# Two GNN layers on one core: the constants' loads move behind the first panel, and two operations of the degree chain move from GpSimd to VectorE

**Profile.** The page is one execution under the profiler, slowest core; times in us unless marked ns, Lnnn a source line. Parts: engine busy times, 40 slices in busy tenths (PEclk is TensorE's granted clock), DMA queues, the critical chain, the costliest instruction groups (busy, mean ns, idle before and its releaser), DMA issues.

```text
span 508.6 us, 5318 instructions
## 1 busy us (share of the span) xinstructions
PE 436.0 (86%) x1592; PEld 286.0 (56%) x1592; DVE 385.1 (76%) x501; ACT 203.8 (40%) x282; POOL 85.4 (17%) x106
## 2 busy tenths in 40 slices
PE   0016777989999999999999988999999999999992
PEld 0012334444444444455675776887878777787871
DVE  3869696959485393598877687979797979797972
ACT  1000000000000000331566668778787878787861
POOL 0030202010100200202134432030303030303031
PEclk9999596989999999999999998999999999999997
DMA  8999949497899678664554176458989898988200
GB/s 340 416 421 419 422 164 406 187 362 320 323 421 421 280 250 316 209 239 165 182 180 158 61 247 247 166 193 334 369 327 354 343 365 336 352 343 350 94 21 21
DMA packets 21763, 141.41 MB, mean 278 GB/s; under 512 B 2545, under 2 KB 2801, under 8 KB 5105
## 3 DMA queue, kind: packets, MB, share of 16 engines
q1 hardware_dynamic: 19872, 138.42, 69.3%
q10 hardware_dynamic: 1872, 2.77, 1.5%
HBM read 139.08 MB, written 2.10 MB: 278 GB/s over the span
## 4 chain that ended last, share of the span: by engine, by line
issue 39%; PE 22%; DVE 16%; POOL 14%; DMA 5%; ACT 1%; SPq 1%; POOLq 0%; DVEq 0%
PE bank L758 19%; DVE work L555 11%; POOL rstd L406 5%; DMA blocks<-adj_in 4%; POOL vareps L401 3%; POOL negmean L402 3%; POOL clamped L390 2%; PE bank L801 2%; POOL power L393 1%; DVE lo_a L569 1%; ACT feat L451 1%; DVE work L579 1%; DMA result_slots<-adj_in 1%; DVE scaled L592 1%; SPq L341 1%
## 5 line engine op out<-in xcount | busy, mean ns | idle before, releaser
L429 ACT ACTIVATE hi_a<-blocks 128x1024 fp32r<-128x1024 f32 x152 | 156.3, 1053 | 247.7 <-PE bank L758 205.9
L569 DVE TENSOR_TENSOR lo_a<-blocks,hi_a 128x1024 fp32r<-128x1024 f32 x152 | 180.3, 1216 | 42.3 <-ACT hi_a L429 41.3
L758 PE MATMUL bank<-blocks,scaled 128*128 128x512 f32 x272 | 126.1, 615 | 0.3 <-DVE rowsum L584 0.3
L758 PEld LDWEIGHTS bank<-blocks,scaled 128*128 128x128 f32 x272 | 53.2, 198 | 63.8 <-issue 62.9
L555 DVE TENSOR_TENSOR work<-work,blocks 128x2048 f32<-128x2048 f32 x34 | 77.9, 2290 | 2.7 <-DMA blocks<-adj_in 0.6
L773 PE MATMUL bank<-hi_a,hi_x 128*128 128x512 f32 x192 | 76.3, 398 | 3.8 <-DVE lo_a L569 3.8
L774 PE MATMUL bank<-lo_a,hi_x 128*128 128x512 f32 x192 | 75.5, 393 | 0.0
L775 PE MATMUL bank<-hi_a,lo_x 128*128 128x512 f32 x192 | 75.5, 393 | 0.0
L773 PE MATMUL bank<-hi_a,hi_y 128*128 128x512 f32 x112 | 47.2, 422 | 6.3 <-DVE lo_a L569 5.5
L390 POOL TENSOR_SCALAR clamped<-rowsum 128x4 f32<-128x4 f32 x8 | 14.8, 1850 | 211.0 <-DVE rowsum L584 211.0
L758 PE MATMUL bank<-result_slots,scaled 128*128 128x512 f32 x88 | 43.1, 636 | 7.7 <-DVE scaled L592 5.9
(11 more groups left out here) (66 smaller groups left out, 384.7 us busy)
## 6 DMA issues: line engine op xcount, KB each, us to landing
blocks<-adj_in SPq DMA_DIRECT2D x109, 1024.0 KB, 6.6
result_slots<-adj_in SPq DMA_DIRECT2D x12, 1024.0 KB, 7.6
staging_slots<-adj_in SPq DMA_DIRECT2D x9, 1024.0 KB, 16.6
feat<-x_in SPq DMA_DIRECT2D x8, 256.0 KB, 15.6
out<-work ACTq DMA_DIRECT2D x8, 256.0 KB, 2.0
b_sb<-b_in ACTq DMA_DIRECT2D x2, 256.0 KB, 11.5
w_sb<-w0t_in ACTq DMA_DIRECT2D x1, 64.0 KB, 5.3
w_sb<-w_in ACTq DMA_DIRECT2D x1, 64.0 KB, 7.5
```

The source lines that it names most:

```text
L429: nc.scalar.activation(hi_a[:, buf, :], slot_of(slot)[:, h * HALF:(h + 1) * HALF], ACT.Copy).then_inc(hi_ready, 1)
L569: nc.vector.tensor_tensor(lo_a[:, (2 * static + h) % NLO, :], slot_of(slot)[:, h * HALF:(h + 1) * HALF], hi_part, ALU.subtract).then_inc(l ...
L758: last = nc.tensor.matmul(bank[u.I][:, :], scaled[:, u.J, k * F:(k + 1) * F], slot_of(u.load.slot)[:, k * B:(k + 1) * B], start=opens(u.I) ...
```

**Old kernel.**

- timed runs: 510.95 to 511.48 us, median 511.1 us (3 runs)
- profiled execution's span: 508.6 us (the profile gives no other time for that execution)
- TensorE busy: 436.0 us (86%)
- VectorE busy: 385.1 us (76%)
- ScalarE busy: 203.8 us (40%)
- GpSimd busy: 85.4 us (17%)
- TensorE's mean granted clock: 0.967
- 0 to 60 us: TensorE 16.25 us, VectorE 41.39 us, GpSimd 7.89 us busy, DMA 403 GB/s
- 60 to 120 us: TensorE 52.09 us, VectorE 48.30 us, GpSimd 6.10 us busy, DMA 301 GB/s

**Reference program.**

```python
def _L0_gnn_ref(X, A, W, b):
    A_hat = A + jnp.eye(A.shape[0], dtype=A.dtype)
    deg = jnp.sum(A_hat, axis=1)
    d = jnp.where(deg > 0, jax.lax.rsqrt(deg), 0.0)
    A_norm = d[:, None] * A_hat * d[None, :]
    out = A_norm @ X
    return out @ W.T + b

def _L1_gnn_ref(x, adj, kernel, bias, beta):
    scale = jnp.reciprocal(jnp.sum(adj, axis=1) + beta)
    agg = adj @ x + beta[:, None] * x
    return scale[:, None] * agg @ kernel + bias

x = _layernorm(x + _L0_gnn_ref(x, adj, W0, b0), axis=-1)
x = _layernorm(x + _L1_gnn_ref(x, adj, kernel, bias, beta), axis=-1)
```

**Change tried.** The five loads of constants leave ScalarE's queue; SyncE issues them behind the loads of panel 0. TensorE's wait for them stands behind the stages of layer 0. The addition of 1 with the maximum, and the addition of 1 with the comparison, leave GpSimd; VectorE does them right behind its copy of `rowsum`. The power and the product stay on GpSimd.

```diff
@@ sync
                     load(l)
                     if n == NP - 3:
                         sync.dma_start(feat[:, LAST - t, :], x_v[LAST - t, :, :]).then_inc(x_in[t], 16)
+                if t == 0:
+                    for dst, src in ((b0_sb, b0), (w0_sb, w0t), (w1_sb, w1), (b1_sb, b1), (beta_sb, beta)):
+                        sync.dma_start(dst[:, :], src).then_inc(consts_in, 16)
@@ gpsimd
             for t in range(NP):
-                pool.wait_ge(rowsum_saved, t + 1)
+                pool.wait_ge(clamped_ready, t + 1)
                 cols = columns(LAST - t)
-                nc.gpsimd.tensor_scalar(clamped[:, :], rowsum[:, cols], 1.0, TINY, ALU.add, ALU.max).then_inc(pool_step, 1)
-                nc.gpsimd.tensor_scalar(positive[:, :], rowsum[:, cols], 1.0, 0.0, ALU.add, ALU.is_gt).then_inc(pool_step, 1)
-                pool.wait_ge(pool_step, 3 * t + 2)
                 nc.gpsimd.tensor_tensor(power[:, :], clamped[:, :], neg_half[:, :], ALU.pow).then_inc(pool_step, 1)
-                pool.wait_ge(pool_step, 3 * t + 3)
+                pool.wait_ge(pool_step, t + 1)
                 nc.gpsimd.tensor_tensor(dinv[:, cols], power[:, :], positive[:, :], ALU.mult).then_inc(dinv_ready, 1)
@@ scalar
-            for dst, src in ((w0_sb, w0t), (w1_sb, w1), (b0_sb, b0), (b1_sb, b1), (beta_sb, beta)):
-                act.dma_start(dst[:, :], src).then_inc(consts_in, 16)
             act.wait_ge(ident_done, 1)
@@ vector
             def save_rowsum(t):
                 vec.wait_ge(rowsum_ready, t + 1)
                 nc.vector.tensor_copy(rowsum[:, columns(LAST - t)], bank[LAST][:, 0:T]).then_inc(rowsum_saved, 1)
+                vec.wait_ge(rowsum_saved, t + 1)
+                if t >= 1:
+                    vec.wait_ge(dinv_ready, t)
+                link(nc.vector.tensor_scalar(positive[:, :], rowsum[:, columns(LAST - t)], 1.0, 0.0, ALU.add, ALU.is_gt))
+                nc.vector.tensor_scalar(clamped[:, :], rowsum[:, columns(LAST - t)], 1.0, TINY, ALU.add, ALU.max).then_inc(clamped_ready, 1)
@@ tensor
             pe.wait_ge(consts_set, 1)
-            pe.wait_ge(consts_in, 80)
             for t, stage in enumerate(stages):
                 for u in stage:
                     layer0_block(u)
                 sum_degrees(t)
             pe.wait_ge(rowsum_saved, NP)
+            pe.wait_ge(consts_in, 80)
```

More of the change, by code:

```diff
@@ L260, in two_gnn_layers @@
         pool_step, vec_step, act_step = sem("pool_step"), sem("vec_step"), sem("act_step")
-        dinv_ready = sem("dinv_ready")
+        clamped_ready, dinv_ready = sem("clamped_ready"), sem("dinv_ready")
         y_ready = sem("y_ready")
@@ L387, in _ @@
             for t in range(NP):
-                pool.wait_ge(rowsum_saved, t + 1)
+                pool.wait_ge(clamped_ready, t + 1)
                 cols = columns(LAST - t)
-                nc.gpsimd.tensor_scalar(clamped[:, :], rowsum[:, cols], 1.0, TINY, ALU.add, ALU.max).then_inc(pool_step, 1)
-                nc.gpsimd.tensor_scalar(positive[:, :], rowsum[:, cols], 1.0, 0.0, ALU.add, ALU.is_gt).then_inc(pool_step, 1)
-                pool.wait_ge(pool_step, 3 * t + 2)
                 nc.gpsimd.tensor_tensor(power[:, :], clamped[:, :], neg_half[:, :], ALU.pow).then_inc(pool_step, 1)
-                pool.wait_ge(pool_step, 3 * t + 3)
+                pool.wait_ge(pool_step, t + 1)
                 nc.gpsimd.tensor_tensor(dinv[:, cols], power[:, :], positive[:, :], ALU.mult).then_inc(dinv_ready, 1)
             def deviation(e):
-                steps = 3 * NP + 3 * e
+                steps = NP + 3 * e
                 pool.wait_ge(var_ready, e + 1)
```

**After the run.** Faster: a run takes 0.92% less time than it did.

| | before | after |
|---|---|---|
| timed runs, median | 511.02 us (510.04 to 511.48, 4 runs) | 505.94 us (505.63 to 507.46, 4 runs) |
| ratio after / before | | 0.9908, 95% interval 0.9886 to 0.9930 |
| span of the profiled execution | 508.6 us | 503.8 us (that execution took 505.63 us) |
| VectorE busy | 385.1 us | 387.6 us |
| GpSimd busy | 85.4 us | 79.5 us |

The kernel became 5.1 us faster, where 2.2 us were forecast; the time lies under the range.

The account below looks back on a forecast made before the run. Until about 105 us VectorE sets the pace, its first stretch paced by transfers. Gains of 1.3 to 2.0 us at the start and 0 to 1.6 in panel 0, minus 0.2: about 2.2 us less, 508.9 us, range 507.2 to 510.6.

Parts of the forecast that it names:

- nothing net: Panels 1 to 3: the comparison, about 0.3 us, leaves VectorE's idle time; two added operations with a wait cost about 0.3 us.
- a gain in panel 0: Panel 0: the addition may wait for a block and the power slip in ahead of it, up to 1.6 us more.
- The loads: Start: constants queued behind panel 0 let its last block land up to 2 us sooner; counted as 1.3 to 2.0 us.
- the power would be held up: GpSimd's power, beside VectorE's addition, is held up as the first operation was, then takes its 1.04 us.
- The rival: GpSimd's power and product both held up, idle time stays 1.91 us, 0.3 us more in five to seven panels: 511.6 us.
- The last panel: Last panel: VectorE idles only 0.16 us for the result, so the added operations cost about 0.2 us.

**Why the prediction was right and wrong.**

**The main cause.** Of the 5.1 us between the medians (511.02 and 505.94 us), about 3.6 us are the change, 1.8 us by the moved loads of constants and 1.7 us by the two operations moved from GpSimd to VectorE; the other 1.5 us are chance. Both kernels have two levels of time, depending on whether TensorE's clock falls at its wait near 105 us, and three of the four timed runs of the kernel before lay near its slower level, three of the four of the kernel after at or near its faster one. With that wait filled by seven small matmuls, so that the clock doesn't fall there, the kernel before took 509.12 us and the kernel after 505.54 us, 3.58 us less. The moved loads alone are worth 1.8 us (507.41 against 509.22 us), the moved operations alone 1.7 us (507.56 against 509.22 us); these are medians of the executions of the faster level.

Two steps of the forecast of 508.9 us failed. It counted the moved operations as nothing net behind panel 0, where they gain in panels 1 and 2 and outside the span. And it took the time before as one number. With the first miss alone the time would have been about 511.0 - 3.6 = 507.4 us, still in the range of 507.2 to 510.6 us; the levels brought it under the range. The range would have held it partly by luck, since its lower end came in large part from a gain in panel 0 for a reason that proved wrong (below).

**The loads: right in mechanism and size.** The prediction said that the constants' 1.98 us on the DMA engines stood ahead of panel 0's last block, and counted 1.3 to 2.0 us. The last addition of panel 0 starts at 23.71 us instead of 25.59, 1.88 us sooner. VectorE sets the pace up to about 100 us, so the gain lasts: the transfer that the first long run of matmuls waits for is released at 99.08 us instead of 102.04, with the gain of the chain in it. With the loads alone moved, VectorE waits 0.46 us for panel 1's second block, as foreseen, and the long run starts 1.62 us sooner (105.36 instead of 106.98 us). With both parts moved it doesn't wait there: its own two operations fill that time.

**The chain: the mechanism right, the size too small.** The prediction said that the power would be held up beside VectorE's addition, and it was: 3.02 us in panel 1, against 1.01 us in panel 3, where VectorE was idle. The Trainium skill ("SBUF — State Buffer", "Who interferes with whom") says that a VectorE instruction with two SBUF inputs contends with a GpSimd instruction that reads SBUF; the traces agree, with the numbers just given. The rival, in which the product is held up too and VectorE's idle time stays 1.91 us, fell: the product took 0.20 us. The step that failed took only the comparison, some 0.3 us, off VectorE's idle time of each panel, and set 0.3 us for the two added operations against it: nothing net. In panel 1 the idle time fell by 1.91 - 1.26 = 0.65 us. The kernel before had there, beside its addition of 56.67 us:

```profile
56.56 0.16 DVE L584 COPY rowsum<-bank 128x4 f32<-128x4 f32 x1 [1.96 <-PE bank L801]
...
59.14 0.23 POOL L391 TENSOR_SCALAR positive<-rowsum 128x4 f32<-128x4 f32 x1
59.45 1.03 POOL L393 TENSOR_TENSOR power<-clamped,neg_half 128x4 f32<-128x4 f32 x1
```

Between the addition's end and the power's end lay 1.52 us before (60.48 - 58.96: the end of the first operation, the comparison, the power, and the gaps between the three), and lie 0.88 us after (57.79 - 56.91). The first operation's end and gap leave this path too, and a power that has waited since before the addition's end finishes sooner than 1.04 us after it; the forecast took off the comparison alone. The two operations on VectorE cost 0.39 us (the addition starts 0.50 us behind the copy's start instead of 0.11). So panel 1 gains 0.26 us, not nothing, and panel 2 the same. A part that no step of the forecast held lies outside the span: the time exceeds it by 1.73 to 1.83 us in every run with the two operations on VectorE, and by 2.08 to 2.23 us in every run with them on GpSimd whose span is on record. Why stays open. With the operations alone moved, the profiled execution is 1.2 us shorter in its span and 0.4 us outside it than that of the filled kernel before.

**Panel 0.** The extra 0 to 1.6 us were foreseen there for a reason that didn't come about: the power did not slip in ahead of the addition (it starts at 30.74 us, 0.10 us behind it). A gain came all the same, 0.55 us (36.63 - 34.20 us for the scaling, less the 1.88 us). VectorE does a second operation there behind the addition. Before, the comparison fell beside that one and took 0.65 us, and the power came after it; now the comparison is off GpSimd, and the power ends 0.16 us behind that second operation:

```profile
34.33 0.69 DVE L561 TENSOR_TENSOR blocks<-blocks,ident 128x512 f32<-128x512 f32 x1
34.46 0.65 POOL L391 TENSOR_SCALAR positive<-rowsum 128x4 f32<-128x4 f32 x1
35.19 1.04 POOL L393 TENSOR_TENSOR power<-clamped,neg_half 128x4 f32<-128x4 f32 x1
36.31 0.20 POOL L395 TENSOR_TENSOR dinv<-power,positive 128x4 f32<-128x4 f32 x1
36.63 0.88 DVE L592 TENSOR_SCALAR scaled<-feat,dinv 128x128 f32<-128x128 f32 x4 [1.61 <-POOL dinv L395]
```

These are lines of the kernel before; after, the second operation runs from 32.96 to 33.65 us and the power ends at 33.81. With the operations alone moved, VectorE's idle time in panel 0 is 0.54 us instead of 1.61.

**The last panel** loses what was said: its scaling comes 5.03 us after the copy (238.58 - 233.55) instead of 4.87 (243.08 - 238.21), 0.16 us for the two added operations. In the last panel but one the scaling comes 4.18 us after the copy instead of 4.31, a gain of 0.13 us. In panels 3 to 5 TensorE's matmuls are the chain of waits, and the moved operations give nothing that shows in it.

**What the prediction left out.** It took 511 us as one number. The kernel before has two levels, about 509.2 and 510.9 us, and the kernel after has them too, about 505.5 and 507.2 us; the median jumps between them. A few runs lie outside both: 510.04 and twice 512.3 us before, 506.20 us after, and 506.22 us with the wait filled. In the slower profiled executions TensorE's clock falls near the end of its wait near 105 us or just behind it: the granted clock of the kernel before was 1.00 up to 106.5 us, 0.50 of full speed (its level of 1.2 GHz) in each half microsecond from 107 to 109.5 us, and then 1.00 (2.4 GHz) again, and 64 matmuls took 29.18 us instead of 27.70. Filling the wait removed the slower level in both kernels: none of 12 and of 6 runs lay there. The kernel after, measured again, had four of six executions on the slower level and a median of 507.18 us, so the change moves the levels and didn't remove one. The Trainium skill ("TensorE: Matmul & The Clock Gate", "What's actually happening") says that the gate's observation doesn't restart with the kernel, so that the point where the clock changes varies from run to run. That fits one kernel at two levels; no run here shows the gate's own timing, and why the clock falls in one execution and not in the next stays open.

**What to carry to other kernels.**

Read a chain of small operations on two engines from where the long operation beside it ends. An operation that is held up until then costs only its remainder and its gap (here 0.10 us were left of a 0.24 us operation, and 0.88 of a 1.01 us one), and taking it off pays by that remainder. Loads that nobody needs early belong behind those that set the pace of the first stage, even when the bytes stay the same (1.8 us here). Before a few microseconds of difference are explained, look for groups among the single runs and compare group with group; a short idle time of TensorE between dense stretches, here 1.3 to 1.8 us, is a place where they can arise.

**What the runs showed that was not expected.**

- The kernel after, with a wait of 1.79 us or less behind full-speed work (and about 1 us of 1-column matmuls), has its clock fall in one execution and not in another: the first eight matmuls behind the wait took 3.67 us after an idle time of 1.79 us, and 5.37 us after one of 1.32 us. So the longer idle time isn't what told the two apart. Filled with 14 matmuls of 128 columns, the wait of the kernel before gave back less than the filling cost (510.50 us); with 7 it gave one level, the lower (509.12 us).
- A part of the chain's gain lies outside the span. In the profiled executions the time exceeds the span by 2.13 us with the loads alone moved (507.53 - 505.4) and by 2.16 us in the filled kernel before (509.16 - 507.0), but by 1.75 us with the chain alone moved (507.55 - 505.8) and by 1.83 us in the kernel after (505.63 - 503.8). The other runs on record divide in the same way, without an overlap. These 0.3 to 0.4 us go with the two operations' leaving GpSimd; what they are stays open.
